# Four graph blocks in one pipeline: another order of all steps, first loads by their first use, and GpSimd's bias without its wait for the diagonal

## The chip, the core and the metric

The kernel runs on one core of one Trainium2 chip. The metric is the time of one execution on the device, in microseconds (us). Before the change its median is 3339.05 us in three runs (3336.84 to 3345.06).

The names used here: PE is TensorE, which multiplies matrices and writes to PSUM; DVE is VectorE, ACT is ScalarE, POOL is GpSimd, and SP is SyncE, which does nothing here but issue the DMAs. Each engine works through its own queue in order; an instruction may wait for a semaphore that another engine counts up, and all that is queued behind it then waits too.

## The reference

The input is 64 graphs of 128 nodes with 384 features each, and one adjacency matrix of 0 and 1 per graph. Four blocks follow each other, each with a residual connection and a layernorm:

```python
# x: (64, 128, 384), adj: (64, 128, 128)
x = layernorm(x + L0(x, adj))   # 2 layers: exp(h.mL' + h.mR' by triangle) * adj, normalized, times h.W_lin; norm, relu
x = layernorm(x + L1(x, adj))   # 12 heads: softmax(q.k' * scale + 2 * adj) v, then Wo
x = layernorm(x + L2(x, adj))   # 2 layers: softmax(h.h') * adj, normalized; upper part times hl,
                                #           lower part times hr, diagonal times hs; norm, relu
x = layernorm(x + L3(x, adj))   # 12 heads, as L1, with adj once
return x
```

In a layer of L2, `hr = h @ wr.T + b_r`. The addition of `b_r` is what is called the bias below. The diagonal is that of the normalized attention, one number per node.

## The kernel before

**Tiles.** Two graphs (a pair) are handled together, 32 pairs in all. The features are in the free dimension, 2 x 384 per partition, and the nodes are the partitions. Every product is made in three parts from two fp16 halves of each operand: ScalarE writes the high half of a matrix (a step named `.hi`), VectorE the low half (`.lo`), and PE multiplies high by high, high by low and low by high.

**Jobs and steps.** PE's work on a pair is cut into jobs, each of which fills one of four tiles of PSUM. Job I of a block transposes its input. In L0, mL, mR and H are projections, U the scores, C the weighted sum, T a transposition, with 0 or 1 for the layer. In L2, S are the scores, X a transposition of them, hl, hr and hs the three projections, C the sum, T as before. In L1 and L3, Q, K and V are projections, S0 to S3 the scores of three heads each, X0 to X3 their transpositions, P0 and P1 the products with V, T and Y the output projection. What other engines do with a job's tile are steps with the job's name and a part: `L3.X0.lo` is VectorE's low half of X0's tile. F stands for the residual and layernorm of L0 and L2: `F.res` (VectorE, L1051 in the profile, relu and addition of x), `F.stats`, `F.root` (POOL), `F.shift` (VectorE, L1045, on two numbers per partition), `F.norm`.

**The order.** One text, `WALK` (L90), lists all steps of a turn in their order, and each engine walks through it, leaving out what is not its own. A minus sign ahead of a step says that it belongs to the pair of one turn earlier: in the turn in which L0 works on pair k, L1 and L2 work on k-1 or k-2, and L3 on k-3. So in every turn each block takes some pair through some part of its work, and no engine waits within one pair if the order is good. `PLACES` (L66) gives each job its PSUM tile; a job waits, in `tile_free` (L581), until the tile's user before it has been read by VectorE or ScalarE. The first four turns and the last ones are written out; the rest are a loop whose body holds two turns (`LOOP_START` and `LOOP_TURNS`, L129), so the head of the body is passed in every second turn.

**The start.** The 20 weights come through three staging buffers. Of each, ScalarE writes the high half (L776) and VectorE the low half (L938); then SP loads the next but two into its buffer. `with_weights` (L424) mixes these steps into the first two turns: first the load of x and adj and six weights, then one weight behind each step of L0. SP issues the parameters (rows and columns of biases and scales, L468) when it comes to the fourth weight. PE waits for six weights before its first job (L576) and for all before L1.I of the first pair (L597). VectorE waits for all parameters behind the ninth weight (L942), GpSimd before its first step (L1243).

**Copies.** After Q and after K of L1 and L3, SP copies parts of the high and low halves to other partitions, 24 small DMAs for a pair and block (the steps `stack_hi` and `stack_lo`, from L502 on); the scores S wait for them.

**GpSimd.** It takes square roots (`root`, L1284), the low half of V, some additions of rows, and the bias of hr0 and hr1 in L2 (L1290), in place on `h_r`, which ScalarE has written from PSUM (`hr0.out`). Before that it waits for the diagonal (L1288), a step of VectorE:

```python
elif part == "bias":
    pool.wait_ge(g_diag.sem, g_diag.at(kind, l, turn))
    pool.wait_ge(ps.reader(kind, job), ps.read_by["S"].at(kind, job, turn))
    pool.tensor_tensor(h_r[:, :, :], h_r[:, :, :], both_graphs(rows[f"L2_br{l}"]), ALU.add)\
        .then_inc(g_biased.sem, 1)
```

Of the kernel before, what the change touches and what calls it, by code (L numbers as in the profile page):

```python
# [86 lines left out]
VECTOR_LINKS = 30  # L87
# [4 lines left out]
    --L2:I ---L3:S0.add -L0:H1.out ---L3:S0.max --L2:I.hi --L2:I.lo -L0:U1 -L0:U1.mask ---L3:S1 ---L3:S2
    ---L3:S0.exp ---L3:X0 ---L3:S1.add -L0:U1.add -L0:U1.exp ---L3:S1.max --L2:S0 ---L3:X0.hi -L0:U1.adj
    ---L3:S2.add ---L3:X0.lo -L0:C1 --L2:load -L1:load --L2:S0.max L0:edges -L0:C1.ctx --L2:hs0 -L0:C1.stats
    ---L3:V.lo --L2:S0.exp -L0:C1.root -L0:C1.center -L0:C1.apply -L0:F.res -L0:F.stats L0:load --L2:hr0 -L0:F.root
    --L2:hl0 --L2:S0.delta --L2:S0.diag -L0:F.shift --L2:hr0.out --L2:X0 --L2:hs0.out ---L3:S1.exp ---L3:S3
    --L2:X0.mask ---L3:X1 --L2:hl0.out -L0:F.norm ---L3:S2.max -L1:I ---L3:S3.add --L2:hr0.bias -L1:I.hi -L1:I.lo
    --L2:C0 ---L3:X1.hi -L1:Q ---L3:X1.lo ---L3:S3.max ---L3:xb ---L3:S2.exp --L2:C0.ctx ---L3:S3.exp ---L3:P0
    --L2:C0.stats ---L3:X2 ---L3:X3 -L1:xb L0:masks -L1:Q.hi ---L3:X2.hi ---L3:P0.out --L2:C0.root -L1:K
    -L1:Q.stack_hi -L1:Q.lo ---L3:X3.hi --L2:C0.shift ---L3:X2.lo --L2:C0.norm --L2:T0 -L1:K.hi --L2:T0.relu  # L100
    ---L3:X3.lo ---L3:P1 -L1:K.lo L0:I ---L3:P1.out --L2:T0.hi ---L3:T --L2:T0.lo ---L3:T.hi --L2:S1 -L1:K.stack_hi
    ---L3:T.lo --L2:S1.max -L1:K.stack_lo --L2:hr1 L0:I.hi --L2:S1.exp --L2:hr1.out --L2:S1.delta L0:I.lo
    --L2:hr1.bias --L2:hl1 --L2:S1.diag ---L3:Y --L2:X1 --L2:hl1.out ---L3:Y.res --L2:X1.mask ---L3:Y.stats
    -L1:Q.stack_lo --L2:hs1 --L2:hs1.out -L1:S1 -L1:S1.add ---L3:Y.root ---L3:Y.shift -L1:S1.max --L2:C1
    ---L3:Y.norm -L1:S1.exp -L1:S0 --L2:C1.ctx L0:mL0 -L1:S0.add -L1:X1 L0:mL0.hi --L3:load -L1:X1.hi L0:mR0
    -L1:S0.max --L2:C1.stats --L2:C1.root --L2:C1.center -L1:V --L2:C1.apply L0:mR0.hi -L1:X1.lo L0:mL0.lo
    L0:mR0.lo -L1:S0.exp --L2:F.res L0:U0 --L2:F.stats L0:U0.mask -L1:X0 -L1:S2 --L2:F.root -L1:V.out -L1:X0.hi
    --L2:F.shift -L1:V.hi L0:H0 L0:U0.add -L1:X0.lo -L1:S2.add ---L3:store L0:U0.exp -L1:S3 -L1:S2.max --L2:F.norm
    L0:H0.out -L1:S3.add L0:U0.adj -L1:S3.max --L3:I -L1:V.lo --L3:I.hi --L3:I.lo -L1:S2.exp L0:C0 L0:C0.ctx
# [1249 lines left out]
```

## Time and profile before

| | |
|---|---|
| median of three runs | 3339.05 us (3336.84 to 3345.06) |
| the profiled execution | 3332.41 us, of which the span from first to last instruction is 3330.7 us |
| mean granted clock of PE | 0.964 of full speed |
| PE busy | 3007.3 us, 90% of the span |
| VectorE busy | 2520.3 us, 76% |
| ScalarE busy | 1640.7 us, 49% |
| GpSimd busy | 670.1 us, 20% |
| DMA | 43 GB/s on average |

PE is busy in nine tenths or more of every slice of the span but the first two and the last two. The shares are averages: VectorE's 76% says nothing on whether a certain step of it comes in time, and that is read from the waits of PE and from the timeline of a turn. In the rows below, a line number such as L1045 is that of the kernel before; names like `ht_lo`, `pt_lo`, `h_s` and `h_r` are buffers, with the block's name or number left out: `pt_hi` and `pt_lo` are the halves of a transposed score tile X, `ht_hi` and `ht_lo` those of I and T.

### The profile page before, as it was taken

To read this page: it belongs to the slowest core of one execution; us is meant where nothing else is said; L and a number is where in the kernel's file an instruction comes from. 1 tells how busy PE (TensorE), PEld (TensorE's weight loads), DVE (VectorE), ACT (ScalarE), POOL (GpSimd) and SP (SyncE) were. 2 spreads that over 40 slices of the span, in tenths; PEclk is the share of its full clock that TensorE was granted. 3 is DMA by queue.
4 is the path that set the end of the run, shared out by engine and by line. 5 is a ranking of instruction groups with operands and counts; after the bars stand their busy time and mean duration, and the time that the engine had idled before them with its cause. 6 is when DMAs were issued, how large, how long until landed. Compare 5 with 4: busy or idle time off the path is not lost.

```text
span 3330.7 us, 74999 instructions
## 1 busy us (share of the span) xinstructions
PE 3007.3 (90%) x27392; PEld 2281.2 (68%) x27392; DVE 2520.3 (76%) x5398; ACT 1640.7 (49%) x3413; POOL 670.1 (20%) x654
## 2 busy tenths in 40 slices
...
DMA packets 244254, 142.13 MB, mean 43 GB/s; under 512 B 29312, under 2 KB 243840, under 8 KB 243840
## 3 DMA queue, kind: packets, MB, share of 16 engines
...
## 4 chain that ended last, share of the span: by engine, by line
PE 60%; DVE 23%; issue 9%; ACT 3%; DVEq 3%; SPq 1%; DMA 1%; POOL 0%; ACTq 0%; POOLq 0%
PE ps L543 46%; PE ps L672 4%; DVE sc L1149 3%; PE ps L570 3%; PE ps L721 2%; DVEq L918 2%; DVE L_small L915 2%; DVE pt_lo L1157 2%; DVE L_h_l L1024 1%; PE ps L661 1%; DVE L_h_l L1009 1%; DVE L_neg_max L1136 1%; ACT h_s L826 1%; PE ps L713 1%; DVE L_h_l L1051 1%
## 5 line engine op out<-in xcount | busy, mean ns | idle before, releaser
L543 PE MATMUL ps<-w_hi,L_ht_hi 128*128 128x384 f16 x1536 | 505.4, 329 | 31.7 <-issue 26.4
L861 ACT ACTIVATE sc<-sc,L_neg_max 128x128 f32<-128x128 f32 x1536 | 471.2, 389 | 75.4 <-DVE L_neg_max L1136 75.4
L543 PE MATMUL ps<-w_lo,L_ht_hi 128*128 128x384 f16 x1536 | 504.2, 328 | 0.0
L543 PE MATMUL ps<-w_hi,L_ht_lo 128*128 128x384 f16 x1536 | 504.0, 328 | 0.0
L1284 POOL TENSOR_TENSOR L_small<-L_small,neg_half 128x2 f32<-128x2 f32 x192 | 145.1, 756 | 1477.0 <-DVE L_small L1204 812.5
L543 PE MATMUL ps<-a_ht_hi,w_hi 128*128 128x256 f16 x1152 | 316.6, 275 | 10.0 <-DVE a_ht_lo L956 4.7
L543 PE MATMUL ps<-L_ht_hi,w_hi 128*128 128x256 f16 x1152 | 317.1, 275 | 5.4 <-DVE L_ht_lo L963 3.5
L543 PE MATMUL ps<-L_ht_lo,w_hi 128*128 128x256 f16 x1152 | 316.9, 275 | 0.0
L543 PE MATMUL ps<-L_ht_hi,w_lo 128*128 128x256 f16 x1152 | 316.8, 275 | 0.0
L543 PE MATMUL ps<-a_ht_lo,w_hi 128*128 128x256 f16 x1152 | 316.4, 275 | 0.0
L543 PE MATMUL ps<-a_ht_hi,w_lo 128*128 128x256 f16 x1152 | 316.1, 274 | 0.0
L1149 DVE SCALAR_TENSOR_TENSOR sc<-adj,ps 128x768 f32<-128x768 f32 x256 | 242.1, 946 | 96.5 <-PE ps L713 92.6
L721 PE MATMUL ps<-ident,sc 128*128 128x128 f32 x1536 | 215.5, 285 | 84.0 <-DVE h_s L1109 59.3
L810 ACT ACTIVATE pt_hi<-ps 128x768 f16<-128x768 f32 x256 | 200.3, 809 | 129.5 <-PE ps L721 125.3
L764 ACT ACTIVATE x<-x,L_small 128x384 f32<-128x384 f32 x128 | 83.4, 699 | 344.1 <-DVE L_small L1045 343.9
L543 PEld LDWEIGHTS ps<-w_hi,L_ht_hi 128*128 128x128 f16 x1536 | 150.9, 98 | 147.1 <-issue 32.5
L1157 DVE TENSOR_TENSOR pt_lo<-ps,pt_hi 128x768 f16<-128x768 f32 x256 | 238.1, 951 | 14.5 <-ACT pt_hi L810 10.8
L801 ACT ACTIVATE m_all<-ps 128x768 f16<-128x768 f32 x128 | 103.8, 811 | 291.8 <-PE ps L543 291.8
L1136 DVE TENSOR_REDUCE L_neg_max<-sc 128x6 f32<-128x768 f32 x256 | 243.2, 950 | 5.5
L721 PEld LDWEIGHTS ps<-ident,sc 128*128 128x128 f32 x1536 | 176.1, 146 | 96.7 <-issue 65.4
L543 PEld LDWEIGHTS ps<-w_hi,L_ht_lo 128*128 128x128 f16 x1536 | 151.3, 98 | 101.5 <-issue 3.2
L543 PEld LDWEIGHTS ps<-w_lo,L_ht_hi 128*128 128x128 f16 x1536 | 151.3, 99 | 91.5 <-issue 2.9
...
## 6 DMA issues: line engine op xcount, KB each, us to landing
stack_q<-qk_hi SPq DMA_DIRECT2D x512, 48.0 KB, 2.0
stack_k<-qk_hi SPq DMA_DIRECT2D x512, 48.0 KB, 1.9
adj<-adj SPq DMA_DIRECT2D x128, 128.0 KB, 2.2
...
stack_k<-qk_lo SPq DMA_DIRECT2D x256, 48.0 KB, 2.0
stack_q<-qk_lo SPq DMA_DIRECT2D x256, 48.0 KB, 1.9
...
```

The source lines that it names most:

```text
L543: mm = pe.matmul(tile, a(k), b(k), start=(k == 0 and n == 0), stop=(k == C - 1 and n == 2))
L570: mm = pe.transpose(tile[:, c * T + g * P:c * T + (g + 1) * P], source[:, g, c * P:(c + 1) * P], ident[:, :])
L672: mm = pe.matmul(tile[:, g * 512:g * 512 + D], gated[:, side, g, :], h[:, g, 0:D], start=(side == 0), stop=(side == 1))
L721: mm = pe.transpose(tile[:, h * P:(h + 1) * P], sc[:, int(l) % 2, h, :], ident[:, :])
L764: a = act.activation(dst[:, g, :], z[:, g, :], ACT.Identity, bias=small[:, 30 + g:31 + g], scale=small[:, 28 + g:29 + g])
L801: act.activation(dst[:, :, :], features_of(ps.tile(kind, job)), ACT.Copy, scale=scale)\
L810: act.activation(pt_hi[:, h0:h0 + HB, :], heads_of(ps.tile(kind, job)), ACT.Copy)\
L861: e = act.activation(sc[:, b % 2, h, :], sc[:, b % 2, h, :], ACT.Exp, bias=neg_max[kind][:, b, h:h + 1])
L1136: dve.tensor_reduce(neg_max[kind][:, b, :], sc[:, b % 2], AX_X, ALU.max, negate=True)\
L1149: dve.scalar_tensor_tensor(sc[:, b % 2], edges, 2.0 if kind == "L1" else 1.0, heads_of(ps.tile(kind, job)), ALU.mult, ALU.add)\
L1157: dve.tensor_tensor(pt_lo[:, h0:h0 + HB, :], heads_of(ps.tile(kind, job)), pt_hi[:, h0:h0 + HB, :], ALU.subtract)\
L1284: pool.tensor_tensor(small[:, at:at + 2], small[:, 22:24], power[:, :], ALU.pow).then_inc(rt.sem, 1)
```

## The change

Four things are changed.

1. `WALK` and `PLACES` are new: every step has another place in the turn, and most jobs another PSUM tile. L1 is now two turns behind L0 for the greater part of its work, and L3's store is four turns behind, so `LOOP_START` becomes 6 and `TURNS` 36 where they were 4 and 35. With `LOOP_START` the turns that are written out ahead of the loop are six. No step is added or taken away.
2. SP's first loads come in another order: x first, then two weights, the adjacency, and a third weight. The parameters are split in two: the six of L0 follow the sixth weight, the other fourteen the last one. The weights are mixed in so that each is split ahead of the first job that reads it, and one more behind most steps of L0.
3. The waits go with that. PE no longer waits for six weights ahead of its first job, nor for all of them ahead of L1.I, but in each projection of the first pair for that weight alone. The waits for parameters stand at the steps of the first pair that read them.
4. GpSimd's bias no longer waits for the diagonal. The semaphore `g_diag` is gone; VectorE's own wait for the diagonal goes through `vector_link`, of which a turn now counts 32.

The core of the diff (the two new tables cut to a line each):

```diff
-L0_WEIGHTS = 6
+FIRST_WEIGHT = {"mL0": 0, "mR0": 1, "H0": 2, "mL1": 3, "mR1": 4, "H1": 5}
+L0_ROWS = ("L0_b0", "L0_b1", "L0_a", "L0_c")
+L0_COLS = ("L0_a", "L0_c")
...
 PLACES = {
-    0: "L0.H1 L3.S1 L0.C1 L2.hr0 L3.S3 L3.X3 L3.T L2.hl1 L2.hs1 L0.mL0 L0.U0 L0.H0 L1.P0 L3.K",
+    0: "L1.P0 L1.X2 L1.P1 L1.T L1.Y L3.S0 L0.C1 L3.X1 L2.hs0 L1.I L3.X2 L3.P1 L2.hr1 L3.Y L2.C1 L1.V "
+       "L0.U0",
...
-VECTOR_LINKS = 30
+VECTOR_LINKS = 32
 WALK = """
-    ---L3:V.hi -L0:mR1.hi --L1:Y.res --L1:Y.stats --L1:Y.root --L1:Y.shift --L1:Y.norm -L0:mR1.lo -L0:H1 ---L3:S0
...
+    --L1:X1.lo -L0:U0.add --L1:X0.lo ----L3:store --L1:S3.max ---L2:F.norm -L0:U0.exp --L1:S2 --L1:V.lo --L2:load
...
         def with_weights(walk, k):
...
+            def take_up_to(n):
+                while weights_mixed["n"] < min(n, len(WEIGHTS)):
+                    mixed.append(("W", str(weights_mixed["n"]), "", None))
+                    weights_mixed["n"] += 1
...
+                if kind == "L0" and job in FIRST_WEIGHT and not part:
+                    take_up_to(FIRST_WEIGHT[job] + 1)
+                elif kind == "L0" and (job, part) == ("I", "hi"):
+                    take_up_to(1)
+                elif kind != "L0" and part != "load" and job != "load":
+                    take_up_to(len(WEIGHTS))
+                mixed.append(step)
+                if kind == "L0" and part and part not in ("add", "adj", "root"):
+                    take_up_to(weights_mixed["n"] + 1)
...
+            sp.dma_start(x0[:, :, :], x_pairs[0]).then_inc(x0_loaded.sem, 16)
+            load_weight(0)
+            load_weight(1)
+            sp.dma_start(adj0[:, :, :], adj_pairs[0]).then_inc(adj0_loaded.sem, 16)
+            sp.dma_start(adjt0[:, :, :], adjt_pairs[0]).then_inc(adj0_loaded.sem, 16)
+            load_weight(2)
...
-                    if n == L0_WEIGHTS - 3:
-                        for name, tile in rows.items():
...
+                    if n == 2:
+                        load_params(L0_ROWS, L0_COLS, l0_params_loaded)
+                    if n + 4 == len(WEIGHTS):
+                        load_params([n for n in rows if n not in L0_ROWS], [n for n in cols if n not in L0_COLS],
+                                    params_loaded)
...
             def row_projection(tile, weight, ht, full, turn):
                 w = WEIGHTS.index(weight)
+                if not turn.from_on(1):
+                    pe.wait_ge(weight_split, w + 1)
...
-            pe.wait_ge(weight_split, L0_WEIGHTS)
...
-                if (kind, job) == ("L1", "I") and not turn.from_on(1):
-                    pe.wait_ge(weight_split, len(WEIGHTS))
...
-                    if n == L0_WEIGHTS + 2:
-                        dve.wait_ge(params_loaded, 16 * (len(rows) + len(cols)))
...
-                                             ALU.mult, ALU.mult).then_inc(g_diag.sem, 1)
-                    dve.wait_ge(g_diag.sem, g_diag.at(kind, l, turn))
+                                             ALU.mult, ALU.mult).then_inc(vector_link, 1)
+                    dve.wait_ge(vector_link, linked(turn))
...
                 elif part == "bias":
-                    pool.wait_ge(g_diag.sem, g_diag.at(kind, l, turn))
                     pool.wait_ge(ps.reader(kind, job), ps.read_by["S"].at(kind, job, turn))
```

What moves is shown at three places, as the instructions of one engine in a row, before and then after. A row has the line, the operation, and what is written from what.

SP's queue at the start, from the third of its DMAs on before (the first three load the first three weights), and from its first on after. `sc`, `stack_q` and `stack_k` are the three staging buffers of the weights, `row_...` are parameters.

```order
L485 DMA adj<-adj 128x2x128
L486 DMA adjt<-adj_t 128x2x128
L480 DMA x<-x 128x2x384
L451 DMA sc<-weights_t 128x3x384
L451 DMA stack_q<-weights_t 128x3x384
L451 DMA stack_k<-weights_t 128x3x384
L451 DMA sc<-weights_t 128x3x384
L470 DMA row_L_b<-vec_L_b 128x384 x2
L470 DMA row_L_a<-vec_L_a 128x384
L470 DMA row_L_c<-vec_L_c 128x384
```

```order
L476 DMA x<-x 128x2x384
L462 DMA sc<-weights_t 128x3x384
L462 DMA stack_q<-weights_t 128x3x384
L479 DMA adj<-adj 128x2x128
L480 DMA adjt<-adj_t 128x2x128
L462 DMA stack_k<-weights_t 128x3x384
L462 DMA sc<-weights_t 128x3x384
L462 DMA stack_q<-weights_t 128x3x384
L462 DMA stack_k<-weights_t 128x3x384
L471 DMA row_L_b<-vec_L_b 128x384 x2
L471 DMA row_L_a<-vec_L_a 128x384
```

The load of x moves ahead of all weights, the adjacency between the second and the third weight, and ahead of the first parameter stand six weights instead of seven. Behind these rows all twenty parameters follow at once before, and after only the six of L0 (four rows, two columns), then the seventh weight.

VectorE in a turn of the loop, from L2's S0.delta on (`exp_adj <- expu, adj`). L1086 to L1092 before are the diagonal, L1045 and L1072 are F.shift, `h_s` and `h_l` the outputs of hs0 and hl0, `gated` is L2's X0.mask, `sc <- adj, ps` L3's S2.add, `pt_lo` L3's X0.lo.

```order
L1078 SCALAR_TENSOR_TENSOR L_exp_adj,L_small<-expu,adj 128x128 x2
L1086 SCALAR_TENSOR_TENSOR expu,L_small<-L_exp_adj,ident 128x128 x2
L1088 SCALAR_TENSOR_TENSOR L_small<-L_small 128x2
L1090 REGISTER_ALU
L1092 SCALAR_TENSOR_TENSOR L_small<-L_small 128x2
L1045 SCALAR_TENSOR_TENSOR L_small<-L_small 128x2
L1105 REGISTER_ALU
L1109 SCALAR_TENSOR_TENSOR h_s<-ps,row_L_bs 128x768
L1098 REGISTER_ALU
L1100 TENSOR_TENSOR L_gated<-ps,tri_strict 128x512
```

```order
L1105 SCALAR_TENSOR_TENSOR L_exp_adj,L_small<-expu,adj 128x128 x2
L1174 REGISTER_ALU
L1178 SCALAR_TENSOR_TENSOR sc<-adj,ps 128x768
L1132 REGISTER_ALU
L1135 REGISTER_ALU
L1136 SCALAR_TENSOR_TENSOR L_h_l<-ps,row_L_bl 128x2x384
L1072 SCALAR_TENSOR_TENSOR L_small<-L_small 128x2
L1184 REGISTER_ALU
L1186 TENSOR_TENSOR pt_lo<-ps,pt_hi 128x768
L1132 REGISTER_ALU
L1136 SCALAR_TENSOR_TENSOR h_s<-ps,row_L_bs 128x768
```

The diagonal has left this stretch (it now stands some twenty steps later, behind L2's C0), and S2.add, hl0.out and L3's X0.lo have come between delta and X0.mask.

GpSimd in the same part of a turn. `half` and `neg_half` are the exponents of the roots (`half` is that of L0's C1), `h_r` is the bias, `x <- x,row_L_bo` the addition of an output bias to x, `v_lo` the low half of L3's V.

```order
L1284 TENSOR_TENSOR L_small<-L_small,half 128x2
L1284 TENSOR_TENSOR L_small<-L_small,neg_half 128x2
L1290 TENSOR_TENSOR h_r<-h_r,row_L_br 128x768
L1302 TENSOR_TENSOR x<-x,row_L_bo 128x768 x2
L1259 TENSOR_TENSOR masks<-adjt,tri_scaled 128x256
```

```order
L1322 TENSOR_TENSOR v_lo<-row_a,v_hi 128x768
L1312 TENSOR_TENSOR L_small<-L_small,half 128x2
L1316 TENSOR_TENSOR h_r<-h_r,row_L_br 128x768
L1312 TENSOR_TENSOR L_small<-L_small,neg_half 128x2 x2
L1316 TENSOR_TENSOR h_r<-h_r,row_L_br 128x768
```

The bias of hr0 has moved ahead of the root of F (the row `neg_half`), where it stood behind it.

## Rows read from the trace of the kernel before

**Rows 1.** windows: us; busy us (instructions) by engine, granted clock, DMA share, GB/s

```profile
1000.00:2000.00 1000.00, 946.11 (x8704) 720.62 (x8702) 794.26 (x1710) 511.93 (x1077) 209.89 (x202) 0.99 0.15 40
1660.00:1663.00 3.00, 3.00 (x13) 2.90 (x14) 3.00 (x4) 0.49 (x2) 0.87 (x2) 0.50 0.00 0
1540.00:1544.00 4.00, 4.00 (x19) 2.02 (x18) 0.00 (x0) 0.22 (x2) 0.00 (x0) 0.57 0.05 13
```

**Rows 2.** timeline, PE, two heads of the loop body: start, us, instruction [idle <-releaser]

```profile
948.77 0.33 PE L543 MATMUL ps<-w_hi,L_ht_hi 128*128 128x384 f16 x1 [2.25 <-issue]
...
2917.79 0.33 PE L543 MATMUL ps<-w_hi,L_ht_hi 128*128 128x384 f16 x1 [1.96 <-issue]
```

**Rows 3.** waits of PE, 1000 to 2500 us: total us, times, longest us

```profile
PE ps L721 <- DVE h_s L1109: 31.5, 15, 2.9
```

**Rows 4.** timeline, PE: a transpose job and its follower; two row projections in succession

```profile
1017.08 0.83 PE L721 MATMUL ps<-ident,sc 128*128 128x128 f32 x6
1017.74 0.50 PE L713 MATMUL ps<-stack_k,stack_q 96*128 96x128 f16 x6
...
1554.35 0.33 PE L543 MATMUL ps<-w_hi,L_ht_hi 128*128 128x384 f16 x1
...
1557.27 0.33 PE L543 MATMUL ps<-w_hi,L_ht_hi 128*128 128x384 f16 x1
```

**Rows 5.** timeline, PE, an odd turn: the jobs L3.X1 and L1.I

```profile
1659.95 1.54 PE L721 MATMUL ps<-ident,sc 128*128 128x128 f32 x6 [2.88 <-DVE h_s L1109]
1661.29 1.49 PE L570 MATMUL ps<-ident,x 128*128 128x128 f32 x6
```

**Rows 6.** timeline, GpSimd and VectorE, the same odd turn

```profile
1657.14 1.80 POOL L1290 TENSOR_TENSOR h_r<-h_r,row_L_br 128x768 f32<-128x768 f32 x1 [0.56 <-DVE L_small L1092]
1657.18 1.77 DVE L1045 SCALAR_TENSOR_TENSOR L_small<-L_small 128x2 f32<-128x2 f32 x1
```

**Rows 7.** line L1045: duration ns min/median/max, first and last start us, forms

```profile
L1045 DVE SCALAR_TENSOR_TENSOR L_small<-L_small x160: 149/153/1774, 105.4 to 3326.3; 128x2 f32<-128x2 f32 x160
```

**Rows 8.** timeline, ScalarE and PE, the start: weight 7, U0, U1, L1.I

```profile
37.34 1.16 ACT L776 ACTIVATE w_hi<-stack_q 128x1152 f16<-128x1152 f32 x1 [10.08 <-DMA stack_q<-weights_t]
47.22 0.29 PE L543 MATMUL ps<-L_ht_hi,m_all 128*128 128x128 f16 x1 [17.86 <-DVE m_all L956]
...
89.61 0.22 PE L543 MATMUL ps<-L_ht_hi,m_all 128*128 128x128 f16 x1
...
107.03 1.30 PE L570 MATMUL ps<-ident,x 128*128 128x128 f32 x5 [10.78 <-ACT x L764]
```

**Rows 9.** timeline, SP's queue: the first parameter copies, and the eighth weight's issue

```profile
14.53 0.96 SPq L470 DMA_DIRECT2D row_L_b<-vec_L_b  x2
...
31.07 0.43 SPq L451 DMA_DIRECT2D stack_q<-weights_t  x1
```

**Rows 10.** timeline, VectorE, an even turn: X0.lo, S0.max; F.res; S0.delta

```profile
1550.40 0.95 DVE L1157 TENSOR_TENSOR pt_lo<-ps,pt_hi 128x768 f16<-128x768 f32 x1
1551.27 0.41 DVE L1063 TENSOR_REDUCE L_small<-ps 128x2 f32<-128x256 f32 x1
...
1557.46 0.96 DVE L1051 SCALAR_TENSOR_TENSOR L_h_l<-L_h_l,x 128x768 f32<-128x768 f32 x1
...
1560.12 0.30 DVE L1078 SCALAR_TENSOR_TENSOR L_exp_adj<-expu,adj 128x128 f32<-128x128 f32 x1
```

**Rows 11.** timeline, PE and ScalarE, L2.T0 to L2.S1; ScalarE's K.hi between

```profile
1575.33 0.82 PE L570 MATMUL ps<-ident,L_h_l 128*128 128x128 f32 x6
1575.53 0.81 ACT L801 ACTIVATE qk_hi<-ps 128x768 f16<-128x768 f32 x1 [0.94 <-PE ps L543]
...
1579.72 0.22 PE L543 MATMUL ps<-L_ht_hi 128*128 128x128 f16 x1 [0.36 <-DVE L_ht_lo L963]
```

**Rows 12.** timeline, SP's queue: first and last group of L3's 24 stack copies

```profile
1619.22 5.13 SPq L515 DMA_DIRECT2D stack_q<-qk_hi  x8
...
1633.26 2.51 SPq L515 DMA_DIRECT2D stack_q<-qk_lo  x4
```

More of the change, by code:

```diff
@@ L85 @@
 LAST_READ["L3"] = LAST_READ["L1"]
-VECTOR_LINKS = 30
+VECTOR_LINKS = 32
 WALK = """
-    ---L3:V.hi -L0:mR1.hi --L1:Y.res --L1:Y.stats --L1:Y.root --L1:Y.shift --L1:Y.norm -L0:mR1.lo -L0:H1 ---L3:S0
[L92 to L109, printed above, removed]
-    -L1:S3.exp -L1:P0 L0:C0.stats --L3:Q -L1:X3 -L1:X2 L0:C0.root --L3:Q.hi -L1:P0.out -L1:X3.hi L0:C0.shift
-    -L1:X2.hi -L1:X3.lo --L3:K --L3:Q.stack_hi L0:C0.norm --L3:K.hi --L3:K.stack_hi -L1:X2.lo L0:T0 --L3:Q.lo
-    L0:T0.relu --L3:K.lo -L1:P1 --L3:V -L1:P1.out --L3:K.stack_lo L0:T0.hi -L1:T L0:T0.lo --L3:V.out -L1:T.hi
-    L0:mL1 -L1:T.lo L0:mL1.hi -L1:Y L0:mL1.lo --L3:Q.stack_lo L0:mR1
@@ new lines @@
+    --L1:X1.lo -L0:U0.add --L1:X0.lo ----L3:store --L1:S3.max ---L2:F.norm -L0:U0.exp --L1:S2 --L1:V.lo --L2:load
+    ---L3:I ---L3:load -L0:U0.adj -L0:H0.out --L1:S2.add ---L3:I.hi ---L3:I.lo --L1:P0 --L1:xb -L0:C0 --L1:S3.exp
+    --L1:S2.max -L0:C0.ctx --L1:S2.exp ---L3:Q ---L3:Q.hi --L1:P0.out --L1:X3 -L0:C0.stats -L0:C0.root --L1:X2
+    --L1:X3.hi ---L3:Q.stack_hi --L1:X3.lo --L1:X2.hi -L0:C0.shift --L1:X2.lo ---L3:K ---L3:Q.lo --L1:P1
+    --L1:P1.out -L0:C0.norm -L0:T0 ---L3:V ---L3:K.hi -L0:T0.relu ---L3:Q.stack_lo -L0:T0.hi -L0:T0.lo
@@ new lines @@
+    ---L3:K.stack_hi ---L3:K.lo --L1:T ---L3:V.out -L0:mL1 -L0:mR1 ---L3:V.hi --L1:T.hi --L1:T.lo -L0:mL1.hi
+    -L0:mL1.lo --L1:Y -L0:mR1.hi -L0:mR1.lo ---L3:K.stack_lo --L1:Y.res --L1:Y.stats -L0:U1 --L1:Y.root ---L3:S1
+    ---L3:S1.add --L1:Y.shift ---L3:S0 --L1:Y.norm -L0:H1 -L0:U1.mask --L2:I ---L3:S2 -L0:U1.add -L0:U1.exp
+    ---L3:S1.max -L0:H1.out -L0:U1.adj --L2:I.hi ---L3:S1.exp ---L3:xb ---L3:S0.add -L0:C1 ---L3:S0.max --L2:I.lo
+    --L2:S0 -L0:C1.ctx -L0:C1.stats --L2:hr0 --L2:S0.max ---L3:X1 ---L3:V.lo ---L3:S0.exp --L2:S0.exp -L0:C1.center
@@ new lines @@
+    --L2:hl0 -L0:C1.root ---L3:X1.hi -L0:C1.apply -L0:F.res ---L3:X1.lo --L2:hr0.out ---L3:X0 --L2:hs0 -L0:F.stats
+    --L2:S0.delta --L2:hr0.bias ---L3:S2.add ---L3:S3 -L0:F.root --L2:hl0.out -L0:F.shift ---L3:X0.hi ---L3:X0.lo
+    --L2:X0 -L0:F.norm ---L3:P0 --L2:hs0.out -L1:I --L2:X0.mask ---L3:S2.max ---L3:S3.add -L1:I.hi -L1:I.lo
+    ---L3:S3.max ---L3:P0.out --L2:C0 --L2:S0.diag -L1:load ---L3:S2.exp -L1:Q --L2:C0.ctx ---L3:S3.exp
+    --L2:C0.stats --L2:C0.root ---L3:X2 -L1:Q.hi -L1:Q.lo --L2:C0.shift ---L3:X2.hi ---L3:X3 -L1:K ---L3:X3.hi
```

73 lines of the change are left out of this document (42 added, 31 removed), and 6 rows, old and new, of the table PLACES.

## The prediction

> **What bounds the kernel now.** I read the windows first: between 1000 and 2000 us TensorE (PE) is busy for 946.11 us [rows 1]. A turn lasts (2917.79 - 948.77) / 20 = 98.45 us, by two loop heads 20 turns apart [rows 2], so PE idles 5.3 us in a turn, and an order can take away that and what the clock costs, no more. Then I asked for whom PE waits [rows 3]; the reader is to see that few places come back in every turn (the window holds 15 of them). The job L3.X1 waits for VectorE's `h_s`, 31.5 us, 2.10 a turn. The head of the loop body waits for nothing that the profile shows, some 2 us in every second turn [rows 2]. The rest, 5.3 - 1.0 - 2.1 = 2.2, is spread over L0.I, L3.X0, L2.X0, L2.S1 and two more. Without the loop head that is 4.3 a turn. A gap also costs an overlap, since a job's record runs 0.17 us into the next one where they stand back to back (0.83 long, the next starts 0.66 later) [rows 4]: with some seven gaps a turn the stalls are worth 4.3 + 7 x 0.17 = 5.5 us a turn.
>
> The worst place, L3.X1, waits 2.88 us in odd turns [rows 5], and so some 1.3 in even ones. Why: in odd turns a VectorE instruction on two numbers, L1045, takes 1.77 us [rows 6], where its median is 0.153 [rows 7]. GpSimd's addition to `h_r` (the bias, 1.80 us) had started 0.04 us before it. And after the 2.88 us the granted clock is 0.50 (1.2 instead of 2.4 GHz) for 3 us [rows 1]: X1 takes 1.54 us and L1.I 1.49 [rows 5], where such six transposes take 0.83 [rows 4]: about 1.34 us more in every second turn.
>
> At the start, PE waits 17.86 us ahead of the first U0 [rows 8].
>
> **Part 1, the first loads.** SP issues 20 parameter copies from 14.53 us on, and the eighth weight behind them at 31.07 [rows 9]. ScalarE sits 10.08 us for it, until 37.34 us, with `mR0.hi` behind it in its queue; U0 starts at 47.22 us [rows 8]. Now x goes first, PE waits only for the weight it reads, six small parameters go early and fourteen after the last weight. I walk the first pair through, with the durations of the profile: the first weight lands some 4 us after its issue, its two splits take 1.16 us on ScalarE [rows 8] and a little longer on VectorE. I.lo is done at 10.9, mL0 and mR0 run until 18.3 (the first at half clock), their low halves queue behind weights 2 to 5 until 23.3, U0 until 26.5. C0 ends at 33, and from there each short step of VectorE or ScalarE has one to three weights ahead of it: T0 ends at 42.5, mL1 runs from 49.5, mR1 until 57.4, its low half is done at 62.4. U1 starts at 62.5; before, at 89.61 [rows 8]. H1 now stands behind U1, which delays C1 by 0.9. So L1.I of the first pair, at 107.03 us before [rows 8], comes at 107.0 - 27.1 + 0.9 = 81: **-26 us**. Bounds: the 10.08 us that ScalarE sat for the eighth weight go in any case, so at least -10; without any weight in the way of the first pair it would be some -32. What is late next is the 24 copies behind L1.Q and L1.K, as before.
>
> **Part 2, the order of the steady turn.** The instructions are the same, so what changes is where PE waits. I go from place to place: two points of PE's queue, the work between them, and the longest chain beside it.
> (a) *H1 to L2.S0.* Behind H1 stand now L2.I, L3.S2 and C1. H1 itself (3.09), H1.out and I.hi (ScalarE, 0.81 each, as any such row [rows 11]; the second starts 0.7 behind the first), I.lo (VectorE, 0.95 [rows 10]) and 0.2 for the four steps from engine to engine follow each other: 5.77 us from H1's start to S0, where PE's own work is 5.33 (2.92, 0.66, 0.34, 1.40). Stall 0.44.
> (b) *L2.S0 to L2.X0*, the worst place of the new order. S0 waits for I.lo, and the same queue of VectorE goes on to L3.X0.lo, for which L2.X0 waits (one PSUM tile). Before, S0.max, C1.ctx, stats, center, apply, F.res and F.stats took 1560.12 - 1551.27 = 8.85 us [rows 10]. They stay in one stretch, and L3.X1.lo, S2.add and hl0.out (0.87 each, the step from 1550.40 to 1551.27 [rows 10]), delta (0.51), F.shift (0.10) and X0.lo (0.95) come among them: 8.85 + 2.60 + 0.51 + 0.10 + 0.95 - 0.2 (two steps that no longer follow their own result) = 12.8. PE has in that time S0 (1.0), three row projections (2.92 each, the step between the two starts [rows 4]), two transposes (0.66 each) and one score job (0.34): 11.4. Stall 1.4. Before, the same stretch held L3.X1 with its 2.10 and two lesser gaps.
> (c) *L2.T0 to L2.S1*: the chain relu, hi, lo is untouched: 4.39 us from start to start [rows 11], with the same jobs between, so the same 1.5.
> (d) Elsewhere covers are thin but there: L0.T0 to mL1 has V and T (4.25 us) against the chain of 4.39, stall 0.14; Q, P1 and L2.T0 come out within 0.1 us of their inputs. I take 0.3 for all.
> Sum 0.44 + 1.4 + 1.5 + 0.3 = 3.7 against 5.5: -1.8 a turn. No stall but the loop head's is over 1.5 us, so the clock should not fall where it fell in odd turns: -0.67 a turn. The loop head itself stays: it now lies ahead of L1.S2, whose input X1.lo is VectorE's first step behind its own head; VectorE reaches that point about 2 us ahead of PE, so the two overlap (0, at worst +0.5 in two turns). L3's copies now have less room: 24 copies take 16.6 us of SP's queue [rows 12] and about 2 to land, 19.5 us behind Q's end, and S1 comes at 20.2. Covered by 0.7.
> Together **-2.5 a turn**; bounds -4 (every stall but c gone) and -0.5 (the thin covers fail). For the 28 turns that are full, -70.
>
> **Part 3, the bias without its wait.** GpSimd adds the bias to `h_r` as soon as hr0.out is written. It no longer meets F.shift, which is in (b). But what does it meet now? From I.lo's end hr0.out is done at 6.45 us (S0, hr0, X1, then X1.hi and hr0.out on ScalarE), so the bias can start at 6.52; F.res, which like L1045 reads two operands from SBUF, starts at 6.17 (before, 1557.46 - 1551.27 = 6.19 us lay between S0.max and it [rows 10]; the same five steps now stand ahead of it from C1.ctx on, which follows I.lo at once). F.res is ahead by 0.35 us, the bias waits 0.6 us for nobody's harm, and is over before delta. Cost 0. If the cover of 0.35 us is gone, the first rival holds.
>
> The Trainium skill (SBUF — State Buffer, section Who interferes with whom) says that a VectorE instruction with two SBUF inputs and a GpSimd instruction that reads SBUF exclude each other for a whole instruction, whichever comes first. By that rule the removed wait was a protection of delta and diag, and its loss could cost up to one bias a turn, 1.8 x 28 = 50 us: 3293. The trace agrees as far as L1045 shows: 1.77 us under a bias of 1.80 [rows 6].
>
> The prologue (6 turns written out instead of 4) and the drain I take as unchanged, each within 8 us.
>
> **Sum.** -26 - 70 = -96. The profiled execution took 3332.4 us (span 3330.7) and would take 3236; the median of the runs shown, 3339.05, is 6.6 above it: **3243 us**.
>
> **Rivals.**
> *The bias comes first* (the other side). Place: F.res in every turn. It starts at 8.3 instead of 6.2, and L2.X0's stall becomes 3.5 us. Price 2.1 x 28 = 59: 3302. If the clock then falls as it does now behind 2.88 us (a mean of 0.57 over 4 us was seen behind a loop head too [rows 1], 1.7 us lost), 3.8 to 4.5 a turn: 3349 to 3369, slower. It decides from the point at which hr0.out is 0.35 us early or F.res as much late. For it: before, 0.04 us decided whether L1045 was held [rows 6]. Against it: both hang on the same I.lo. Chance 0.07 for 3302, 0.05 for 3355.
> *Only the start gains.* The stalls move and are worth as much, since VectorE has a queue of about 80 us of work a turn and any late step pushes the rest: 3339 - 26 = 3313. Chance 0.13.
> *The start does not do what it says.* The weights now queue between the first pair's steps, and if each waits for its copy the chain ends with them; only the 10 us come: 3339 - 10 - 70 = 3259. Chance 0.10.
> *Forecast*: 0.60. The rest, 0.05, is some place that I have not seen, 0.02 of it slower.
>
> **How the numbers follow.** About 0.3% (10 us) is what a measurement of this kernel can tell from no change. Faster by more: 0.60 + 0.07 + 0.13 + 0.10 = 0.90, less 0.02 that the upper cases end within 10 us; slower: 0.05 + 0.02; same: 0.03 + 0.02. The range takes the lower bounds of start and turn (3339 - 32 - 112 = 3195) and reaches up to the case of the start alone, 3313; outside lie the slow end of the first rival, the unseen place and a little below: under 0.2.
>
> **What would show it.** L1.I of the first pair near 81 us. PE's waits: no row of 2 us a turn for `h_s`, but one of about 1.2 for L2.X0 behind `pt_lo`, and the rows for relu and `ht_lo` as before. Two loop heads 20 turns apart by 1920 us. L1051 at 0.96 and no long instruction of two numbers. Wrong would be: F.res at 2 us or more; PE waiting for `stack` copies in every turn; loop heads still 1970 us apart; a granted clock of 0.5 in every second turn.

## The result, and the profile after

The changed kernel takes 3238.31 us (median of four runs, 3234.49 to 3240.08) beside 3337.95 before: a ratio of 0.970 with an interval of 0.9687 to 0.9713. The forecast was 3243. The profiled execution took 3234.49 us, its span is 3232.8.

| | before | forecast | after |
|---|---|---|---|
| L1.I of the first pair | 107.03 us | 81 | 85.92 |
| two heads of the loop, 20 turns apart, per turn | 98.45 us | 96 | 95.55 |
| PE's wait ahead of L2.X0 (before for S0.delta, after for X0.lo) | 0.4 us a turn | 1.4 | 1.2 |
| F.res, if the bias comes beside it | 0.96 us | 0.96 | 0.96 |
| granted clock behind L3.X1 in odd turns / behind a head where it fell (4 us before, 3 us after) | 0.50 / 0.57 | 1.00 / as before | 1.00 / 0.52 |

The windows of the kernel after, as in [rows 1]: PE is busy for 961.43 of 1000 us where it was 946.11.

```profile
1000.00:2000.00 1000.00, 961.43 (x8965) 736.12 (x8964) 802.68 (x1763) 528.76 (x1111) 220.63 (x209) 0.99 0.16 41
1460.00:1463.00 3.00, 3.00 (x44) 2.67 (x44) 2.17 (x3) 1.64 (x5) 0.00 (x0) 0.52 0.00 0
```

The first job behind the head, L1.S2, 20 turns apart (timeline, PE; it answers to [rows 2]): (2796.30 - 885.23) / 20 = 95.55 us.

```profile
885.23 0.45 PE L738 MATMUL ps<-stack_k,stack_q 96*128 96x128 f16 x5 [1.94 <-DVE pt_lo L1186]
...
2796.30 0.40 PE L738 MATMUL ps<-stack_k,stack_q 96*128 96x128 f16 x4 [1.67 <-DVE pt_lo L1186]
```

For whom PE waits, 1000 to 2500 us (total us, times, longest; it answers to [rows 3]):

```profile
PE ps L712 <- DVE pt_lo L1186: 19.2, 16, 1.2
PE ps L738 <- DVE pt_lo L1186: 13.8, 8, 1.9
PE ps L600 <- DVE row_a L1213: 13.7, 16, 1.0
PE ps L600 <- DVE pt_lo L1186: 3.4, 8, 0.4
PE ps L569 <- DVE L_ht_lo L988: 2.6, 8, 0.3
PE ps L600 <- ACT L_h_l L789: 1.5, 8, 0.2
```

The wait for `h_s`, 31.5 us before, is gone, and so are those for relu and for the head (which PE now spends waiting for VectorE). The rows here sum to 54.2 us, 3.5 a turn; those of the same view of before, with the lesser ones, to 80.3, 5.3 a turn. So 1.8 of the 2.9 us that a turn has gained are waits. The clock gave back some 0.5: over the twenty turns between the heads, in windows of 1 us, PE's busy time multiplied by what the granted clock lacked of full speed sums to 1.24 us a turn before and 0.73 after. Some 0.4 is overlap, by estimate: the two views count 97 gaps in 15.2 turns and 64 in 15.7, 2.3 fewer a turn, each at 0.17 us [rows 4].

The place on which the forecast hung most, in VectorE's and GpSimd's timelines (F.res, X1.lo, F.shift, X0.lo; the bias; PE's L2.X0). It answers to [rows 5, 6, 10]:

```profile
1499.68 0.96 DVE L1078 SCALAR_TENSOR_TENSOR L_h_l<-L_h_l,x 128x768 f32<-128x768 f32 x1
1500.56 0.95 DVE L1186 TENSOR_TENSOR pt_lo<-ps,pt_hi 128x768 f16<-128x768 f32 x1
...
1505.25 0.14 DVE L1072 SCALAR_TENSOR_TENSOR L_small<-L_small 128x2 f32<-128x2 f32 x1
1505.32 0.94 DVE L1186 TENSOR_TENSOR pt_lo<-ps,pt_hi 128x768 f16<-128x768 f32 x1
```

```profile
1499.96 2.36 POOL L1316 TENSOR_TENSOR h_r<-h_r,row_L_br 128x768 f32<-128x768 f32 x1 [2.79 <-ACT h_r L865]
```

```profile
1506.39 0.32 PE L712 MATMUL ps<-ident,L_exp_adj 128*128 128x128 f32 x1 [1.22 <-DVE pt_lo L1186]
```

F.res starts 0.28 us ahead of the bias (only 0.15 to 0.17 in every second turn; the forecast had 0.35). It keeps its 0.96 us, and it is the bias that is held, 2.36 us instead of 1.80 (2.48 where the lead is small), as forecast. No instruction of F.shift's line takes over 0.2 us in the turns of the loop; two behind it, at 3075 and 3106 us, take 1.52 and 1.75. From L2.S0's start (1493.57) to L2.X0's are 12.82 us; the forecast counted 12.8.

The start (timeline, PE: U0, U1, C1, L1.I of the first pair; it answers to [rows 8]):

```profile
24.05 0.29 PE L569 MATMUL ps<-L_ht_hi,m_all 128*128 128x128 f16 x1 [4.67 <-DVE m_all L981]
...
64.67 0.29 PE L569 MATMUL ps<-L_ht_hi,m_all 128*128 128x128 f16 x1 [4.67 <-DVE m_all L981]
...
73.39 1.53 PE L686 MATMUL ps<-L_h_l,L_exp_adj 128*128 128x385 f32 x4 [0.95 <-issue]
85.92 1.30 PE L600 MATMUL ps<-ident,x 128*128 128x128 f32 x5 [11.00 <-ACT x L789]
```

U1 comes 2.2 us later than I walked it, and from U1 to L1.I it takes 21.25 us where I had 17.4 + 0.9.

The head of the loop (timelines of VectorE and PE): VectorE stands 2.75 us for nothing that the profile shows, ahead of X1.lo, its first instruction behind its own head; PE's first two jobs, L1.S2 and L3.I, wait for it, and L3.I takes 1.54 us at half clock, where such a job takes 0.82.

```profile
1457.83 1.82 DVE L1186 TENSOR_TENSOR pt_lo<-ps,pt_hi 128x768 f16<-128x768 f32 x2 [2.75 <-issue]
```

```profile
1458.85 0.51 PE L738 MATMUL ps<-stack_k,stack_q 96*128 96x128 f16 x6 [1.81 <-DVE pt_lo L1186]
1459.78 1.54 PE L600 MATMUL ps<-ident,x 128*128 128x128 f32 x6 [0.43 <-DVE pt_lo L1186]
```

### The profile page after: what moved, and what is told of

The parts are those of the page before. It is cut to its first block, busy times and chain, and to the rows that moved or that the text cites. A ratio compares the mean times of both kernels' runs of the same rounds, so it can differ in the third digit from the quotient of the medians.

```text
span 3232.8 us, 74418 instructions
## 1 busy us (share of the span) xinstructions
PE 2984.8 (92%) x27392; PEld 2273.7 (70%) x27392; DVE 2485.5 (77%) x5398; ACT 1641.8 (51%) x3413; POOL 678.3 (21%) x654
## 4 chain that ended last, share of the span: by engine, by line
PE 59%; DVE 17%; issue 16%; ACT 3%; DVEq 2%; POOL 1%; SPq 1%; DMA 0%; POOLq 0%; ACTq 0%
PE ps L569 42%; PE ps L697 4%; PE ps L600 4%; PE ps L746 3%; PE ps L686 2%; DVE pt_lo L1186 2%; PE ps L738 2%; DVEq L946 2%; DVE L_h_l L1051 1%; DVE L_h_l L1036 1%; DVE L_h_l L1016 1%; DVE L_neg_max L1165 1%; DVE L_small L943 1%; SPq L541 1%; POOL L_small L1312 1%
## 5 line engine op out<-in xcount | busy, mean ns | idle before, releaser
L1316 POOL TENSOR_TENSOR h_r<-h_r,row_L_br 128x768 f32<-128x768 f32 x64 | 134.2, 2097 | 453.7 <-ACT h_r L865 453.7
L746 PE MATMUL ps<-ident,sc 128*128 128x128 f32 x1536 | 202.7, 275 | 9.5 <-ACT sc L889 7.8
L746 PEld LDWEIGHTS ps<-ident,sc 128*128 128x128 f32 x1536 | 177.0, 142 | 21.1 <-issue 8.6
```

Source lines behind the costliest of these rows:

```text
L746: mm = pe.transpose(tile[:, h * P:(h + 1) * P], sc[:, int(l) % 2, h, :], ident[:, :])
```

## The experiments

Ratios are to the kernel before, run on the same chip; its median there was 3334 to 3338 us. A difference between runs of different chips is therefore good to some 5 us. My theory is that of the prediction: start and order add up, the bias is harmless only by the place of F.res, and the head of the loop costs by itself. The rivals stand in the expectations.

### Do the parts add up?

**start_alone**: the changed kernel with the old tables and the old wait (the diff is to the changed kernel).

```diff
 PLACES = {
-    0: "L1.P0 L1.X2 L1.P1 L1.T L1.Y L3.S0 L0.C1 L3.X1 L2.hs0 L1.I L3.X2 L3.P1 L2.hr1 L3.Y L2.C1 L1.V "
+    0: "L0.H1 L3.S1 L0.C1 L2.hr0 L3.S3 L3.X3 L3.T L2.hl1 L2.hs1 L0.mL0 L0.U0 L0.H0 L1.P0 L3.K",
...
                 elif part == "bias":
+                    pool.wait_ge(g_diag.sem, g_diag.at(kind, l, turn))
```

> The new first loads with the old order of steps, and the bias waits for the diagonal as before. If the parts add up, this run gains what L1.I of the first pair gained between the two traces (107.03 to 85.92 us, -21) and nothing else: about 3317 us, L1.I near 86, and loop heads still about 1970 us apart over 20 turns. If the start's gain were given back in the first turns (the last weights or parameters arriving later for somebody else), the time would stay near 3338.

3314.56 us, ratio 0.9932 (0.9914 to 0.995): 23 us less than the kernel before (3337.91). L1.I of the first pair is at 86.78 us, and PE's wait for `h_s` is unchanged, 31.5 us in 15 times. The start gains some 20 us (20 by L1.I, 23 by the medians), and nothing is given back.

**order_alone**: the kernel before with the new tables, without the wait of the bias (the diff is to the kernel before).

```diff
 PLACES = {
-    0: "L0.H1 L3.S1 L0.C1 L2.hr0 L3.S3 L3.X3 L3.T L2.hl1 L2.hs1 L0.mL0 L0.U0 L0.H0 L1.P0 L3.K",
+    0: "L1.P0 L1.X2 L1.P1 L1.T L1.Y L3.S0 L0.C1 L3.X1 L2.hs0 L1.I L3.X2 L3.P1 L2.hr1 L3.Y L2.C1 L1.V "
...
                 elif part == "bias":
-                    pool.wait_ge(g_diag.sem, g_diag.at(kind, l, turn))
```

> The old first loads with the new order of steps and the free bias. If the parts add up, the turns are worth -77 us (from L1.I of the first pair to the end 3223.7 us before and 3146.9 after): about 3261 us, with the two-turn period at 191 us as in the changed kernel. If the new order needs the new start (its first turns being written out six instead of four), the time is off 3261 by more than 5 us.

3288.08 us, ratio 0.9857 (0.9839 to 0.9876): a miss by 27 us. The steady turn has the same order and yet takes 96.7 us. The one place that differs is the head. In VectorE's timeline it stands twice there, ahead of its first instruction and again ahead of its second:

```profile
1485.96 0.96 DVE L1157 TENSOR_TENSOR pt_lo<-ps,pt_hi 128x768 f16<-128x768 f32 x1 [2.58 <-issue]
1488.24 0.96 DVE L1157 TENSOR_TENSOR pt_lo<-ps,pt_hi 128x768 f16<-128x768 f32 x1 [1.32 <-issue]
```

PE's L3.I then waits 1.85 us here and 1.85 to 2.15 in all twelve heads, instead of 0.43.

**order_alone_pad**: the same with four small instructions more ahead of everything.

```diff
             dve.memset(v_hi[:, :, :, :], 1.0).then_inc(ones_ready, 1)
+            for n in range(4):
+                dve.memset(G["L0"]["small"][:, 56 + 2 * n:58 + 2 * n], 0.0)
```

> The run order_alone with four small memsets more on VectorE at the very start, written to columns that nobody reads. In order_alone (3288 us, 27 above what the parts add up to) VectorE stood twice at each head of the loop for nothing that the profile shows, 2.6 us ahead of its first instruction and 1.3 to 1.6 ahead of its second; in the changed kernel only once. If the second stand comes from where the loop's code lies behind the code ahead of it, four instructions more may move it away: about 3261 us, and L3.I waits 0.4 us at the head instead of 1.9. If it comes from the old start itself, 3288.

3256.19 us, ratio 0.9756 (0.974 to 0.9773). The second stand is gone from all heads, and PE's wait ahead of L3.I is 0.43 us again. The DMA view tells what went with it. Of the two queues that load instructions, number 14 moved 112 packets in order_alone and 100 here (packets, MB, share):

```profile
q14 instruction: 112, 0.92, 0.1%
```

```profile
q14 instruction: 100, 0.82, 0.1%
```

That is one packet fewer for each of the twelve heads: three in the 7 us around the head at 1486 us of order_alone, of which one lies between the two instructions shown, and two around the head here. So the 27 us were no matter of start or order; they came with one more load of code at each head. The runs below that edit the changed kernel's order do not have it: between 1000 and 2500 us VectorE stands 21 us in 8 times for nothing that the profile shows in bias_first, diag_early, diag_early_wait and wait_behind_root, as in the changed kernel, and 33 us in 16 times in order_alone. The order is worth 3336.4 - 3256.2 = 80 us, the start 23; together 103, against 100 for both at once. The rival that only the start gains is ruled out.

### The bias and its wait

**bias_free_old**: the kernel before, only the wait taken away.

```diff
                 elif part == "bias":
-                    pool.wait_ge(g_diag.sem, g_diag.at(kind, l, turn))
                     pool.wait_ge(ps.reader(kind, job), ps.read_by["S"].at(kind, job, turn))
```

Not shown of this edit: VectorE's own wait for the diagonal goes through `vector_link`, as in the changed kernel.

> The old start and the old order; only GpSimd's wait for the diagonal is gone. By my theory (a VectorE instruction with two operands in SBUF and GpSimd's bias hold each other for the whole instruction) the bias starts at the end of F.root, in the midst of the diagonal: in even turns the diagonal's second instruction is held some 1.6 us, so L3.X1 waits 2.5 us instead of 1.21, in odd turns it comes out as now. That is +0.65 a turn, +18 us, and with the clock falling in even turns too up to +37: 3355 to 3375 us. The rival, that the wait itself was the cost and nothing but F.shift is held, gives odd turns back their 1.6 us: about 3316 us.

3444.21 us, ratio 1.032 (1.0299 to 1.0342): slower, as I expected, but by 106 us instead of 17 to 37. Timelines of GpSimd and of VectorE in one turn:

```profile
1509.21 1.90 POOL L1288 TENSOR_TENSOR h_r<-h_r,row_L_br 128x768 f32<-128x768 f32 x1
1511.07 1.79 POOL L1300 TENSOR_TENSOR x<-x,row_L_bo 128x768 f32<-128x768 f32 x1
```

```profile
1509.37 1.75 DVE L1087 SCALAR_TENSOR_TENSOR L_small<-L_small 128x2 f32<-128x2 f32 x1
1511.16 1.72 DVE L1091 SCALAR_TENSOR_TENSOR L_small<-L_small 128x2 f32<-128x2 f32 x1
```

```profile
1514.20 0.47 PE L720 MATMUL ps<-ident,sc 128*128 128x128 f32 x1 [4.46 <-DVE h_s L1108]
```

I had looked at the bias and not at what stands behind it: L3.xb follows at once, and each of the two holds one instruction of VectorE's diagonal. In this turn these are the two on two numbers; in the next the first is the diagonal's second product (1.88 us at 1610.78, where 0.29 is usual) and the second one on two numbers (1.74 at 1612.59). So it comes in turns of both parities. PE's wait for `h_s` rises from 31.5 to 66.4 us in 15 turns, 2.3 a turn or 65 us in all; PE's mean granted clock falls from 0.964 to 0.951, to which I put the rest. In the old order the wait protected VectorE.

**bias_first**: the changed kernel, F.res behind X1.lo.

```diff
-    ---L3:X1.hi -L0:C1.apply -L0:F.res ---L3:X1.lo --L2:hr0.out
+    ---L3:X1.hi -L0:C1.apply ---L3:X1.lo -L0:F.res --L2:hr0.out
```

> The changed kernel with F.res put behind L3.X1.lo on VectorE, so that it starts 0.9 us later; the work ahead of L3.X0.lo is the same. The bias, which F.res beat by 0.28 us, now starts some 0.6 us ahead of it. By the first rival of the prediction F.res is then held to the end of the bias (2.1 us instead of 0.96), the bias falls back from 2.36 to 1.80, and L2.X0 waits some 2.4 us instead of 1.2: +32 us, about 3270; with the clock falling behind it up to 3305. If the two only share, the time stays at 3238 and F.res at 0.96.

3290.99 us, ratio 0.9871 (0.9851 to 0.989): 53 us slower than the changed kernel. VectorE and GpSimd:

```profile
1521.69 2.14 DVE L1078 SCALAR_TENSOR_TENSOR L_h_l<-L_h_l,x 128x768 f32<-128x768 f32 x1
```

```profile
1521.20 1.81 POOL L1316 TENSOR_TENSOR h_r<-h_r,row_L_br 128x768 f32<-128x768 f32 x1 [2.78 <-ACT h_r L865]
```

Now the bias starts first and keeps its 1.81 us, and F.res is held, 2.14 instead of 0.96. PE pays at two places: 0.89 us ahead of L3.S3, which needs S2.add, and 1.37 ahead of L2.X0; the granted clock is 0.50 behind them (1530 to 1532 us). PE's waits are 0.8 us a turn more than in the changed kernel (65.9 us in 15.4 turns against 3.5 a turn), some 23 us in all; the rest goes with the clock, whose mean is 0.958 instead of 0.969. This is the first rival of the prediction, brought about by an edit of the order.

**diag_early**, **diag_early_wait** and **wait_behind_root**: the changed kernel with the diagonal back behind delta; the second also with the wait of both biases, as before; the third with the wait and the bias behind F.root (the diff is that of the first).

```diff
-    --L2:S0.delta --L2:hr0.bias ---L3:S2.add ---L3:S3 -L0:F.root --L2:hl0.out
+    --L2:S0.delta --L2:S0.diag --L2:hr0.bias ---L3:S2.add ---L3:S3 -L0:F.root --L2:hl0.out
...
-    --L2:C0 --L2:S0.diag -L1:load
+    --L2:C0 -L1:load
```

> The changed kernel with the diagonal's step of layer 0 of L2 put back right behind delta on VectorE; the bias stays free. The diagonal (0.78 us) then lies in the chain that ends with L3.X0.lo, for which L2.X0 waits 1.2 us: the stall becomes 2.0, +0.78 a turn, +21 us, about 3260 us. If the clock then falls behind it as it does behind the loop head, up to 3295. If VectorE had room there, 3238.

> As the run diag_early, and the bias waits for the diagonal again. The difference between the two is the price of the wait alone in the new order. The bias would start at about 4.3 us behind F.res's end instead of 0.3 behind its start, run beside S2.add and hl0.out, which read one operand from PSUM, and end about when F.shift is due: 0 to +0.3 a turn, 3260 to 3268 us. If S2.add and hl0.out are held by it as F.shift was before, +1.8 a turn: about 3310 us.

> The run diag_early_wait (3334 us) with GpSimd's bias behind F.root instead of ahead of it; the bias still waits for the diagonal. If the 42 us between diag_early and diag_early_wait were a matter of GpSimd's queue (F.root stands behind the waiting bias, and F.shift and L3.X0.lo wait 0.7 us for it, whereupon the clock falls for longer), they go: about 3292 us, that of diag_early. If the bias beside S2.add and hl0.out was the cost, 3334 stays.

diag_early takes 3291.89 us (0.9872, 0.9853 to 0.9891), 54 more than the changed kernel: the stall of 0.8 us came out as 0.7 ahead of L3.S3 and 0.2 more ahead of L2.X0, and the granted clock is 0.50 behind it (1532 to 1534 us). diag_early_wait takes 3334.11 (1.0001, 0.999 to 1.0013), where I expected 3260 to 3268. Its GpSimd and VectorE show what I missed:

```profile
1545.48 1.81 POOL L1319 TENSOR_TENSOR h_r<-h_r,row_L_br 128x768 f32<-128x768 f32 x1 [7.41 <-DVE L_small L1120]
1547.25 0.70 POOL L1313 TENSOR_TENSOR L_small<-L_small,neg_half 128x2 f32<-128x2 f32 x1
```

```profile
1547.98 0.16 DVE L1073 SCALAR_TENSOR_TENSOR L_small<-L_small 128x2 f32<-128x2 f32 x1 [0.72 <-POOL L_small L1313]
```

S2.add and hl0.out are not held (0.95 us each); but F.root stands behind the waiting bias, and F.shift, then X0.lo, then PE (2.21 us) wait for it. wait_behind_root takes 3287.9 us (0.9854, 0.9837 to 0.987): the 42 us are gone. So with the diagonal there the wait by itself costs nothing; what costs is where it stands in GpSimd's queue, and the diagonal where it stands in VectorE's. That taking the wait away is what lets both go elsewhere is argued, not shown: the wait with the diagonal left behind C0 was not tried, since by my reading C0 would stand for it.

### The head of the loop

**before_loop14** and **loop13**: more turns in the loop's body, 14 in the kernel before and 13 in the changed one, whose diff is shown.

```diff
-LOOP_TURNS = 2
+LOOP_TURNS = 13
```

> The kernel before with 14 turns in the loop body instead of 2: two passes of the loop's head instead of 14. PE stood 2.04 us at each head and H1 behind it was slowed by some 0.5 us on the mean (0.23 a turn). By that the 12 heads are worth 12 x 2.7 = 32 us: about 3306 us. If a long body costs as much in fetching as the heads did, 3338.

> The changed kernel with 13 turns in the loop body instead of 2: two heads instead of 13. Turns with a head take 97.5 us and those without 93.7, so a head costs 3.8 us there (2.2 us in which PE waits for X1.lo behind VectorE's own head, the rest while the granted clock is 0.5 behind it). 11 heads less: -42 us, about 3196 us. If the clock falls there for another reason than the stall, only 11 x 2.2 = 24: 3214. If a long body costs its own fetching, 3238.

loop13 takes 3195.86 us, ratio 0.9584 (0.9565 to 0.9602): 42 us less than the changed kernel, as expected, so a head costs 42.5 / 11 = 3.9 us there, 2.2 of them waiting; the rest I put to overlap lost and to half clock. It beats both kernels. before_loop14 takes 3267.28 us, ratio 0.9791 (0.9772 to 0.981), where I expected 3306: a head costs (3337.91 - 3267.28) / 12 = 5.9 us in the old order. PE's waits from 1000 to 2500 us of before_loop14:

```profile
PE ps L721 <- DVE h_s L1109: 20.5, 16, 2.9
...
PE ps L543 <- issue: 1.9, 1, 1.9
```

Not only the head's own wait is gone (13.8 us before) but also a third of that for `h_s` [rows 3]. F.shift is held by the bias for 1.77 us in 2 of 32 turns where it was 14: at 1822 us, in the turn behind the only jump back, and at 479 us, in the second turn of the loop's first pass. In the other turns it starts just ahead of the bias (VectorE, GpSimd):

```profile
578.29 0.16 DVE L1045 SCALAR_TENSOR_TENSOR L_small<-L_small 128x2 f32<-128x2 f32 x1
```

```profile
578.33 1.82 POOL L1290 TENSOR_TENSOR h_r<-h_r,row_L_br 128x768 f32<-128x768 f32 x1 [0.64 <-DVE L_small L1092]
```

In the kernel before it started 0.13 us ahead in the turn of a head and 0.04 behind in the next. So the long wait in odd turns [rows 5, 6], and the half clock behind it, came from the loop's head one turn earlier in 12 of the 14 cases, and 0.04 us decide it both ways. With the heads out of the way the two orders differ by 3267.28 - 3195.86 = 71 us, 23 of them the start; so of the 80 us of the new order some 50 are the order itself, and some 30 are that it suffers less from the head (12 x 5.9 - 11 x 3.9 = 28 by the heads).

### Two edits at places that the forecast named

**x0lo_loop13**: loop13 with F.shift and X0.lo ahead of hl0.out.

```diff
-    ---L3:S2.add ---L3:S3 -L0:F.root --L2:hl0.out -L0:F.shift ---L3:X0.hi ---L3:X0.lo
+    ---L3:S2.add -L0:F.shift ---L3:S3 -L0:F.root ---L3:X0.hi ---L3:X0.lo --L2:hl0.out
```

> The run loop13 (3195.9 us) with F.shift and L3.X0.lo put ahead of hl0.out on VectorE. L2.X0, which waits 1.2 us a turn for X0.lo, then waits some 0.35; behind it L3.P0, which needs hl0.out's PSUM tile, waits some 0.5 that it did not. Net -0.37 a turn, -10 us: about 3186 us. If P0 takes all of it back, 3196.

3196.93 us, ratio 0.9578 (0.9562 to 0.9594): no gain. PE's waits from 1000 to 2500 us:

```profile
PE ps L759 <- DVE L_h_l L1136: 9.7, 16, 0.6
PE ps L600 <- ACT L_h_l L789: 5.2, 16, 0.5
PE ps L712 <- DVE pt_lo L1186: 4.8, 16, 0.4
```

L2.X0's wait fell from 18.6 to 4.8 us, L3.P0 took 9.7 of it for hl0.out, L2.T0 1.8 more than in loop13, which leaves 2.3 us; and the one gap that became two costs, by estimate, an overlap of 0.17 in each of 16 turns, 2.7.

**h1_early**: H1 of L0 ahead of U1.

```diff
-    -L0:mL1 -L0:mR1 ---L3:V.hi
+    -L0:mL1 -L0:mR1 -L0:H1 ---L3:V.hi
...
-    --L1:Y.norm -L0:H1 -L0:U1.mask
+    --L1:Y.norm -L0:U1.mask
```

> The changed kernel with H1 right behind mR1, ahead of U1. Only the first pair is asked for: there H1 (3.95 us at half clock, behind a U1 of 4.02 us at half clock) delayed C1 by 3.6 us where I had 0.9. With H1 in the 4.7 us in which PE waits for mR1's low half, U1 should run at the full clock, and L1.I of the first pair come at 82.8 to 84.7 us instead of 85.9. If C1 waits for the chain of U1 (mask, add, exp, adj) anyway, 85.9 stays. In the steady turn U1 comes 2.9 us later and C1 waits for it: some +2.8 a turn, 3300 us or more.

3379.25 us, ratio 1.0126 (1.0104 to 1.0149), as the steady turn made one expect. PE in the first pair (U1, C1, L1.I):

```profile
63.81 0.23 PE L569 MATMUL ps<-L_ht_hi,m_all 128*128 128x128 f16 x1 [0.30 <-DVE m_all L981]
...
68.92 0.98 PE L686 MATMUL ps<-L_h_l,L_exp_adj 128*128 128x385 f32 x1 [2.93 <-POOL L_exp_adj L1302]
82.82 0.45 PE L600 MATMUL ps<-ident,x 128*128 128x128 f32 x1 [11.00 <-ACT x L789]
```

C1 follows U1 by 5.1 us, as before the change, instead of 8.7, and L1.I comes 3.1 us earlier than in the changed kernel. So H1's place and the clock behind that wait are what delayed C1. Part of it is lost again: C1 itself now runs at half clock (2.90 us instead of 1.53) behind its wait of 2.93.

## Where the prediction was right, and where it was not

- **Part 1, the start: mis-sized by 5 us.** -21 by the trace and -23 by start_alone, against -26. The step "H1 now stands behind U1, which delays C1 by 0.9" failed, since it left out the clock: PE had stood 4.67 us for mR1's low half, and behind that U1 ran at half clock (3.82 us to H1's start, 2.0 at the full one) and H1 in its first part (3.95 us, where such a projection takes 2.92 [rows 4]). C1 needs H1.out, which ends at 73.28 us, and so came 8.72 us behind U1's start where it was 94.71 - 89.61 = 5.10: 3.6 later. The other 2.2 lie in the walk up to U1, which came at 64.67 instead of 62.5; in which of its steps was not looked into.
- **Part 2, a to d: right in kind, each a little too long.** The stalls a and b came out as 0.1 and 1.2 (0.44 and 1.4), c stayed 4.38 us from T0 to S1, though most of its wait moved ahead of L3.T (0.7 to 1.0 us, for P1.out), and d was near 0; no wait of PE in this window names a stack copy. The row for relu, which was to stay, is gone: PE now waits ahead of L3.T instead. The forecast's -1.8 a turn is without the head and with 0.17 us of overlap for each gap. By that count the two views give 66.5 / 15.2 + 5.9 x 0.17 = 5.4 before, where the forecast had 5.5, and 37.0 / 15.7 + 3.1 x 0.17 = 2.9 after, where it had 3.7: -2.5. That the views by themselves, with the head and without overlap, also differ by 1.8 is chance.
- **Part 2, the clock: right for the odd turns, wrong for the head.** "The clock should not fall where it fell in odd turns" held. But it falls now behind the head, where the forecast left all as it was: to 0.50 behind 11 of 12 heads, where it fell behind 3 of 13 before. The head's two waits of 1.81 and 0.43 us lie close together, and L3.I takes 1.54 us. The net was -0.5 a turn, not -0.67. The reason given, that no other stall is over 1.5 us, does not carry over: in diag_early the clock fell behind waits of 0.72 and 1.37 us.
- **Part 2, the head: "the two overlap (0, at worst +0.5 in two turns)" was right for PE's wait**, 2.2 us for 2.0. What I did not see is the clock behind it, and that the head's price in the old order was far more than its own 2 us (5.9 by before_loop14), since it set up the odd turn's hold.
- **Part 3, the bias: right, by 0.28 us, and by 0.15 in every second turn.** Half of the cover that was counted was there, so this was in part luck. bias_first shows what hung on those 0.28 us: 53 us, for a hold of 1.2 us with the clock falling behind it, where the first rival had 59, or 106 to 126 with the clock, for a hold of 2.1. The rule of the Trainium skill that stood there (SBUF — State Buffer, section Who interferes with whom) is borne out in both directions: the bias took 2.36 us beside F.res when it came second, F.res 2.14 beside the bias when that came first. By that rule the wait was a protection that could cost one bias a turn if lost; bias_free_old shows it for the old order, at 106 us and two instructions a turn.
- **The sum.** The span fell by 97.9 us: 21.1 up to L1.I of the first pair, and 76.8 from there to the end (3223.7 before, 3146.9 after); the forecast had 26 and 70. The start was forecast 5 us too good and the rest 7 us too dear. That these two misses nearly cancel, so that the total came out within 5 us, is luck.
